# Two Mamba, attention and expert layers in one launch: the first layer's experts for the last two parts of the tokens run as two units of one part

## The chip, the cores and the metric

The kernel runs on one core of a Trainium2 chip. The metric is the device time of one execution in microseconds (us). The engines are named as in the profile: PE (TensorE), DVE (VectorE), ACT (ScalarE), POOL (GpSimd) and SP (the queue that issues most DMAs). Each engine takes its instructions in the order in which they are written, and waits for the others through semaphores.

## The reference

The input is 4 sequences of 1024 tokens with 128 channels, in float32. Two layers follow, each with a mixer and an expert block, every one behind a layer norm and added to its input:

```python
x = x + mamba(layernorm(x))            # 256 inner channels, state of 16, a scan along the sequence
x = x + experts_top2(layernorm(x))     # 8 experts, the two best of each token, W1 128x672, W2 336x128
x = x + linear_attention(layernorm(x)) # 16 heads, running sums that decay along the sequence
x = x + experts_top1(layernorm(x))     # 8 experts, the best one, capacity 256 by order of arrival in groups of 1024

# experts_top2, for expert e: h = x @ W1[e] + b1[e]; a, g = split(h)
#   out += weight(token, e) * ((a * silu(g)) @ W2[e] + b2[e])
```

## The kernel before, in words

The 4096 tokens are cut into NB = 8 **parts** of 512 tokens, two to a sequence. Everything runs in numbered **steps**: each engine has a loop `for t in range(STEPS)`, and at each step it calls the same list of phases, each of which looks up whether it has something to do for some part at that step. Nothing else orders the work: an engine's queue holds, step after step, what the phases wrote, and what stands behind a waiting instruction waits too.

The scan of part b starts at step 15 + 16 b and takes 16 steps, one of the 16 state channels to a step (`inputs_of_scan` and `outputs_of_scan` on POOL, L559 and L567; `scan` and `output_of_scan` on DVE, L1178 and L1186; `decays` on ACT, L707; `add_outputs` on PE, L917). The last scan instruction of part 7 is in step 142. Behind a part's scan come, at fixed distances from its first step: `route` on DVE (the two best experts of each token, and with `slots_of_pairs` a row number for each pair of token and expert), the first layer's experts, attention (`attention`, 19 steps) and the second layer's routing (`moe`, 11 steps, which ends in `dispatch`, four indirect DMAs on POOL, L621).

The first layer's experts run in **units** of two parts, a whole sequence. The pairs of token and expert of a unit are sorted by expert into **tiles** of 128 rows, each expert's rows rounded up to whole tiles, so that the worst case is NTL = (2 x 1024 + 8 x 127) // 128 = 23 tiles, and all 23 always run. POOL scatters the tokens (`experts`, L581: 16 indirect DMAs a unit, two to a step), then there is one tile to a step: SP loads the expert's weights, PE makes gate and up (`gate_up`, L939 and L940), ACT the silu (L795), DVE the product act_s (`gated`, L1305). In groups of GRP = 4 tiles, PE transposes the tokens (fill "xg") and makes the outputs (fill "o", L1003 and L1005), ACT copies these to yo (L785), and SP stores them. Four and ten steps after the last group's outputs POOL gathers the rows of the unit's two parts (L596: 8 indirect DMAs a part, two to a step), and DVE adds them to res (`combine`, L1316), five steps after a part's first gather. The second part's gather waits until the first part is combined, since both go to `got`.

Unit 3, parts 6 and 7, has its tiles in steps 170 to 192, unit 2 in steps 138 to 160. After step 256 the loop ends, and the second layer's experts run for all tokens (`out_y`, L645 is their last line).

PE's short products all go through two PSUM banks in turn, in the order of `side_fills`; each has one reader. `xn_f`, `xg`, `yo`, the act_s ring (AR = 6 tiles), W1 (4 tiles) and W2 (8 tiles) are the rings of the experts. On ACT, silu and tanh belong to one function table and exp and ln to another, and each change between them is a load (L668).

Of the kernel before, what the change touches and what calls it, by code (L numbers as in the profile page):

```python
# [5 lines left out]
P = 128  # L6
ALU = mybir.AluOpType
# [20 lines left out]
def build_program(nc, x, w_in, w_x, w_dt, w_out, cols, router, w1, b1, w2, b2, wqkv, wgate, wao,  # L28
                  wgd, wi, wo, consts, out):
    BATCH, T, D = x.shape  # L30
    H = 512
# [20 lines left out]
    NTL = (2 * T + E * (TR - 1)) // TR  # L52
    GRP = 4
    NG = -(-NTL // GRP)
    MAXT = -(-T // TR)
    W1R, W2R, AR, BCR, UR = 4, 2 * GRP, GRP + 2, 6, 4
# [3 lines left out]
    SCAN0 = 15  # L60
    D_F, D_E, D_C, D_G = 18, 29, 93, 115
    TILE0 = 14
    TILE_AT = [TILE0 + p for p in range(NTL)]
    LOAD_AT = [TILE_AT[p - W1R] + 1 - (2 * N if p < W1R else 0) for p in range(NTL)]
    TOKENS_AT = [TILE_AT[GRP * g] for g in range(NG)]
    OUTS_AT = [TILE_AT[min(GRP * g + GRP, NTL) - 1] + 2 for g in range(NG)]
    GATHER_AT = [OUTS_AT[NG - 1] + 4, OUTS_AT[NG - 1] + 10]
    SOONER = 5
    LAST = 14
# [4 lines left out]
    STEPS = scan_at(NB - 1) + D_G + LAST + 1  # L74

    xT_dram = nc.dram_tensor("bc_scratch", (NB, 2 * N, H), F32, kind="Internal").ap()
    xs_dram = [nc.dram_tensor(f"token_scratch{n}", (NTL * TR, D), F32, kind="Internal").ap() for n in range(2)]
    ys_dram = [nc.dram_tensor(f"expert_scratch{n}", (NTL * TR, D), F32, kind="Internal").ap() for n in range(2)]
# [3 lines left out]
    with ExitStack() as ctx:  # L82
# [44 lines left out]
        tile_no = sb("tile_no", [P, 3 * 8])  # L127
# [23 lines left out]
        xn_f = sb("xn_f", [P, PARTS, NT, D])  # L151
# [28 lines left out]
        st = {n: sb(f"st_{n}", [P, NT, 6]) for n in LN}  # L180
# [11 lines left out]
        pair = sb("pair", [P, PARTS, 2, NT, E])  # L192
        pair_rank = sb("pair_rank", [P, PARTS, 2, NT, E])
# [3 lines left out]
        rk_f = sb("rk_f", [P, PARTS, NT, E])  # L197
        over = sb("over", [P, E, MAXT])
        ntile = sb("ntile", [P, 3, E])
        below = sb("below", [P, NTL, E])  # L200
        emap_f = sb("emap_f", [P, 2, NTL])
        emap = sb("emap", [P, 2, NTL], U32)
        sel = sb("sel", [BK, 2, NTL], BF16)
        slot_f = sb("slot_f", [P, PARTS, 2, NT])
        slot = sb("slot", [P, 2, PARTS, 2, NT], U32)

        res_scale = sb("res_scale", [P, 2, NT])
        d0 = sb("d0", [P, NT, ED])
# [1320 lines left out]
```

## Time and profile before

| | |
|---|---|
| median of 3 runs | 1181.6 us (1179.06 to 1182.51) |
| the profiled execution's own time | 1178.96 us |
| its span, first to last instruction | 1177.2 us |
| busy: PE / DVE / ACT / POOL | 861.5 / 799.6 / 637.7 / 710.9 us |
| granted TensorE clock, mean | 0.837 of full speed |
| table loads on ACT (L668) | 175, 1283 ns each |

The profile is one execution. Its time is its span and 1.8 us around it. Busy shares are a mean over stages that are bound by different things: up to about 820 us scans run, from there to 1126 us only experts, attention and routing of parts whose scan is over, and from 1126 us on the second layer's experts.

### The profile page before, as it was taken

What the parts mean: (1) busy time and instruction counts of PE and PEld (TensorE: products, weight loads), DVE (VectorE), ACT (ScalarE), POOL (GpSimd) and SP (SyncE); (2) the same over time, 40 slices, a digit from 0 to 9 for tenths busy, and PEclk for the clock granted to TensorE, in tenths of its full rate; (3) what the DMA queues carried; (4) which work ended last, traced back from release to release, by engine and by line L of the source; (5) the groups of instructions that cost most, each with busy time, mean ns of one, the idle gap of its engine ahead of it and who ended that gap; (6) DMA issues with size and microseconds to landing.
All of it is one profiled execution on the core that took longest, in us unless ns stands there. A gap on an engine that the chain in (4) does not pass through costs nothing. (4 is left out here: it accounts for less than half of the span.)

```text
span 1177.2 us, 14533 instructions
## 1 busy us (share of the span) xinstructions
PE 861.5 (73%) x4024; PEld 563.0 (48%) x4024; DVE 799.6 (68%) x1741; ACT 637.7 (54%) x1007; POOL 710.9 (60%) x619
## 2 busy tenths in 40 slices
PE   4286786855788998778789977668868798725364
PEld 2032332421346766534557653345767788513254
DVE  5478979886867867677877787995635554656501
ACT  1467374572388889549668864244625364313331
POOL 3697878769866557987847587756106631443133
PEclk9698797986889999888889988678979799756577
DMA  9545434336434666745446555332666465100020
GB/s 283 113 123 127 125 105 123 98 98 178 115 112 119 202 185 192 214 119 149 118 137 177 150 172 184 94 94 81 203 203 200 135 173 168 54 24 12 20 69 27
DMA packets 135377, 155.26 MB, mean 132 GB/s; under 512 B 16070, under 2 KB 85823, under 8 KB 135169
## 3 DMA queue, kind: packets, MB, share of 16 engines
q1 hardware_dynamic: 128208, 138.83, 41.5%
q0 software_dynamic: 7088, 15.51, 4.1%
q8 instruction: 32, 0.52, 0.2%
q14 instruction: 49, 0.39, 0.1%
HBM read 134.35 MB, written 23.25 MB: 134 GB/s over the span
## 5 line engine op out<-in xcount | busy, mean ns | idle before, releaser
L559 POOL TENSOR_TENSOR ring<-chan,ring 128x512 f32<-128x512 f32 x256 | 322.8, 1279 | 167.8 <-DVE ps L1178 89.6
L917 PE MATMUL ps<-ring,consts_s 128*128 128x512 f32 x512 | 299.2, 716 | 83.1 <-POOL ring L567 82.9
L668 ACT ACT_TABLE_LOAD x175 | 224.5, 1283 | 57.4 <-PE ps L957 16.6
L707 ACT ACTIVATE ps<-chan,neg_a 128x512 f32<-128x512 f32 x256 | 175.7, 690 | 135.0 <-DVE ring L1186 66.4
L939 PE MATMUL ps<-xgT,w_s 128*112 128x128 f32 x1104 | 202.8, 310 | 49.1 <-DVE act_s L1305 25.4
L917 PEld LDWEIGHTS ps<-ring,consts_s 128*128 128x128 f32 x512 | 108.6, 228 | 214.3 <-POOL ring L567 110.7
L939 PEld LDWEIGHTS ps<-xgT,w_s 128*112 128x112 f32 x1104 | 168.1, 191 | 73.6 <-issue 31.5
L567 POOL TENSOR_TENSOR ring<-ring 128x512 f32<-128x512 f32 x128 | 164.7, 1287 | 0.4
L940 PE MATMUL ps<-sel,bias_s 72*112 72x128 bf16 x552 | 127.7, 231 | 0.0
L1178 DVE TENSOR_TENSOR_SCAN ring<-ps,carry,ring 128x512 f32<-128x512 f32 x64 | 81.9, 1280 | 65.1 <-ACT ps L707 35.9
L1178 DVE TENSOR_TENSOR_SCAN ring<-ps,ring 128x512 f32<-128x512 f32 x64 | 78.0, 1218 | 47.0 <-ACT ps L707 37.3
L1305 DVE TENSOR_TENSOR act_s<-ps,sg 112x384 f32<-112x384 f32 x92 | 50.8, 552 | 84.1 <-PE ps L940 43.5
L581 POOL DMA_INDIRECT token_scratch<-xn_f,slot x64 | 66.4, 1038 | 51.4 <-DVE slot L1286 35.7
L1186 DVE TENSOR_TENSOR ring<-ps,ring 128x512 f32<-128x512 f32 x128 | 88.5, 692 | 6.5 <-PE ps L917 2.2
L1178 DVE TENSOR_TENSOR_SCAN ps<-ps,ring 128x512 f32<-128x512 f32 x64 | 77.8, 1215 | 20.8 <-ACT ps L707 20.6
L1178 DVE TENSOR_TENSOR_SCAN ps<-ps,carry,ring 128x512 f32<-128x512 f32 x64 | 81.6, 1274 | 7.4 <-ACT ps L707 7.4
L596 POOL DMA_INDIRECT got<-expert_scratch,slot x64 | 67.9, 1061 | 27.1 <-issue 15.7
L940 PEld LDWEIGHTS ps<-sel,bias_s 72*112 72x112 bf16 x552 | 77.0, 139 | 0.0
L1003 PE MATMUL ps<-w_s,act_s 112*128 112x128 f32 x552 | 75.0, 285 | 0.8 <-ACT att L811 0.8
L957 PE MATMUL ps<-nT,w_tap 128*128 128x512 f32 x128 | 67.5, 677 | 10.9 <-ACT chan L753 10.2
L1003 PEld LDWEIGHTS ps<-w_s,act_s 112*128 112x128 f32 x552 | 71.1, 195 | 8.5 <-issue 5.2
L795 ACT ACTIVATE sg<-ps 112x384 f32<-112x384 f32 x92 | 45.1, 490 | 44.4 <-PE ps L940 41.9
(231 smaller groups left out, 1187.5 us busy)
## 6 DMA issues: line engine op xcount, KB each, us to landing
ring<-bc_scratch SPq DMA_DIRECT2D x128, 512.0 KB, 5.7
w_s<-in_w SPq DMA_DIRECT2D x92, 336.0 KB, 3.8
w_s<-in_w SPq DMA_DIRECT2D x92, 168.0 KB, 4.6
xg<-token_scratch SPq DMA_DIRECT2D x20, 256.0 KB, 5.6
expert_scratch<-yo SPq DMA_DIRECT2D x20, 256.0 KB, 5.8
dispatch_scratch<-ring POOLq DMA_DIRECT2D x1, 2064.0 KB, 10.7
chan<-dispatch_scratch SPq DMA_DIRECT2D x8, 258.0 KB, 2.8
res<-in_x SPq DMA_DIRECT2D x8, 256.0 KB, 13.3
```

The source lines that it names most:

```text
L559: G.tensor_tensor(bx[:, g % UR, :], dtu[:, b % 2, h, :], bc[:, m % BCR, 0, :], ALU.mult)\
L567: G.tensor_tensor(hc[:, m % CR, 0, :], hs[:, m % HR, :], bc[:, m % BCR, 1, :], ALU.mult)\
L596: G.indirect_dma_start(out=got[:, c, tt, :], out_offset=None, in_=ys_dram[i % 2], in_offset=bass.IndirectOffsetOnAxis(ap=slot[:, i % 2, pa ...
L668: S.preload_act_table_set(which)
L707: S.activation(dA[:, h, :], dt[:, b % 2, h, :], ACT.Exp, scale=neg_a[:, h, n:n + 1])\
L917: mm(yacc[:, h, :], ident, hc[:, (b * N + n) % CR, h, :], start=False, stop=(n == N - 1)).then_inc(acc_done, 1)
L939: mm(o_, w1_s[:, j % W1R, at:at + IC], tokens, start=True, stop=False)
L940: last = mm(o_, bias_s[:, at:at + IC], which, start=False, stop=True)
L957: last = mm(bank, w_tap[:, s, h * P:(h + 1) * P], nT[:, s:s + H], start=(s == 0), stop=(s == TAPS - 1))
L1003: mm(o_, act_s[:, j % AR, jj * TR:(jj + 1) * TR], w2_s[:, j % W2R, jj, :], start=(jj == 0), stop=False)
L1178: V.tensor_tensor_scan(to, dA[:, h, :], bx[:, g % UR, :], before, ALU.mult, ALU.add)\
L1186: V.tensor_tensor(hc[:, m % CR, 1, :], dA[:, 1, :], bc[:, m % BCR, 1, :], ALU.mult).then_inc(hc_dve, 1)
```

## The change

The units of the first layer's experts are a list now: parts (0, 1), (2, 3), (4, 5), and then part 6 and part 7 alone. A unit of one part has (2 x 512 + 1016) // 128 = 15 tiles, so there are 23 x 3 + 15 x 2 = 99 tiles in place of 92, and 26 groups in place of 24. The steps follow from the list:

| step of | before | after |
|---|---|---|
| tiles of parts 4 and 5 | 138 to 160 | 138 to 160 |
| tiles of part 6 | 170 to 192, with part 7 | 161 to 175 |
| tiles of part 7 | 170 to 192, with part 6 | 176 to 190 |
| scatter of part 6 / part 7 | 156 / 160 | 140 / 156 |
| first gather of part 6 / part 7 | 198 / 204 | 181 / 196 |
| combine of part 6 / part 7 | 203 / 209 | 186 / 201 |
| attention begins, parts 0, 2, 4 | 108, 140, 172 | 108, 140, 172 |
| attention begins, parts 1, 3, 5 | 124, 156, 188 | 119, 151, 183 |
| attention begins, parts 6 / 7 | 204 / 215 | 194 / 205 |
| second routing (`moe`) begins | attention + 22 | attention + 19 |
| second routing of part 7 begins | 237 | 224 |
| steps in all | 257 | 237 |

So the odd parts' attention comes 5 steps sooner too, and every part's second routing 3 steps sooner against its attention. To have room, some buffers are shared (x2n with a buffer of attention, the counts of `slots_of_pairs`, the statistics of the four norms), tokT has a buffer of its own, and the ring of act_s has 5 tiles in place of 6, so that tile j on DVE waits for the outputs of tile j - 5.

```diff
-    W1R, W2R, AR, BCR, UR = 4, 2 * GRP, GRP + 2, 6, 4
+    W1R, W2R, AR, BCR, UR = 4, 2 * GRP, GRP + 1, 6, 4
-    D_F, D_E, D_C, D_G = 18, 29, 93, 115
-    TILE0 = 14
-    TILE_AT = [TILE0 + p for p in range(NTL)]
-    GATHER_AT = [OUTS_AT[NG - 1] + 4, OUTS_AT[NG - 1] + 10]
-    SOONER = 5
+    UNITS = [(0, 1), (2, 3), (4, 5), (6,), (7,)]
+    NTL = [(2 * H * len(unit) + E * (TR - 1)) // TR for unit in UNITS]
...
+    SCAN0, D_F = 15, 18
+    ROUTED, TILE_STEP, OUTS_STEP, GATHER_STEP, COMBINE_STEP = [], [], [], {}, {}
+    for unit, ntl in zip(UNITS, NTL):
+        ROUTED.append(scan_at(unit[-1]) + D_F + 11)
+        first_tile = ROUTED[-1] + NT * len(unit) + 6
+        if TILE_STEP:
+            first_tile = max(first_tile, TILE_STEP[-1] + 1)
+        OUTS_STEP += [first_tile + min(m + GRP, ntl) - 1 + 2 for m in range(0, ntl, GRP)]
+        TILE_STEP += [first_tile + m for m in range(ntl)]
+        for m, b in enumerate(unit):
+            GATHER_STEP[b] = OUTS_STEP[-1] + 4 + 6 * m
+            COMBINE_STEP[b] = GATHER_STEP[b] + 5
...
+    for b in range(NB):
+        ATT.append(max([COMBINE_STEP[b] + 1] + [at + 11 for at in ATT[-1:]]))
+    MOE = [at + 19 for at in ATT]
...
-        x2n = sb("x2n", [P, NT, D])
-        x2nT = tokT = sb("x2nT", [P, H])
+        x2nT = sb("x2nT", [P, H])
+        tokT = sb("tokT", [P, H])
+        x2n = num.rearrange("p (t d) -> p t d", d=D)
...
+            def scatter(u, k):
+                if not 0 <= k < len(UNITS[u]) * NT:
+                    return
+                b, tt = UNITS[u][k // NT], k % NT
+                if k == 0:
+                    pool.wait_ge(slot_ready, u + 1)
...
+            def gather(b, tt):
+                if not 0 <= tt < NT:
+                    return
+                u = UNIT_OF[b]
+                if tt == 0:
+                    wait_last_two(pool, yo_stored, u)
+                    if b:
+                        pool.wait_ge(combined, 2 * b)
...
-                    if part == PARTS - 1:
-                        slots_of_pairs(i)
+                    if b == UNITS[u][-1]:
+                        slots_of_pairs(u)
...
                     if j >= AR:
                         wait_outputs_of(dve, j - AR)
```

Three places of the queues show how instructions move.

DVE, from the last tiles of parts 4 and 5 on (act_s is `gated`; st_moe, var_moe the second routing; att, rden attention). Before:

```order
L1305 TENSOR_TENSOR act_s<-ps,sg 112x384 x3
L1135 BN_STATS st_moe<-res 128x6 x4
L1138 BN_AGGR mv_moe<-st_moe 128x2 x4
L1376 TENSOR_SCALAR var_moe<-mv_moe 128x4
L1377 TENSOR_SCALAR var_moe<-mv_moe 128x4
L1334 SCALAR_TENSOR_TENSOR att<-att 128x512
L1337 SCALAR_TENSOR_TENSOR att<-att 128x512
L1340 SCALAR_TENSOR_TENSOR att<-decay,carry_kv,att 128x512
```

Another 36 rows stand ahead of the next act_s. In the changed kernel, from the last two tiles of parts 4 and 5 on:

```order
L1335 TENSOR_TENSOR act_s<-ps,sg 112x384 x2
L1375 TENSOR_SCALAR rden<-ps 128x64
L1377 RECIPROCAL rden<-rden 128x64
L1379 SCALAR_TENSOR_TENSOR att<-decay,carry_kv,att 128x512
L1382 COPY carry_kv<-att 128x1
L1151 SCALAR_TENSOR_TENSOR rt_moe<-r_moe 128x8
L1152 SCALAR_TENSOR_TENSOR rt_moe<-var_moe,rt_moe 128x8
L1153 SCALAR_TENSOR_TENSOR rstd_moe<-rt_moe,r_moe 128x8
L1413 TENSOR_SCALAR res_scale<-rstd_moe 128x4
L1414 SCALAR_TENSOR_TENSOR res_scale<-mv_moe,rstd_moe 128x4
L1181 TENSOR_SCALAR rows<-res,mv_moe,rstd_moe 128x128 x4
L1335 TENSOR_TENSOR act_s<-ps,sg 112x384 x3
```

The stretch without tiles is gone: part 6's tiles follow part 5's, with attention and routing of earlier parts between them.

POOL, the last four steps of the scan of part 7 (got is a gather, token_scratch a scatter, dispatch_scratch `dispatch`, ring the scan). Before:

```order
L559 TENSOR_TENSOR ring<-chan,ring 128x512 x2
L596 DMA got<-expert_scratch,slot 128x128 x2
L567 TENSOR_TENSOR ring<-ring 128x512
L621 DMA dispatch_scratch<-rows,sidx 2048x258 x4
L559 TENSOR_TENSOR ring<-chan,ring 128x512 x2
L596 DMA got<-expert_scratch,slot 128x128 x2
L567 TENSOR_TENSOR ring<-ring 128x512
```

and in the changed kernel:

```order
L591 TENSOR_TENSOR ring<-chan,ring 128x512 x2
L614 DMA token_scratch<-xn_f,slot 2944x128 x2
L629 DMA got<-expert_scratch,slot 128x128 x2
L599 TENSOR_TENSOR ring<-ring 128x512
L591 TENSOR_TENSOR ring<-chan,ring 128x512 x2
L614 DMA token_scratch<-xn_f,slot 2944x128 x2
L629 DMA got<-expert_scratch,slot 128x128 x2
L599 TENSOR_TENSOR ring<-ring 128x512
```

Two scatters stand in each of the four steps that had two gathers, and the four dispatches have gone up by three steps.

POOL, the last gathers. Before:

```order
L605 TENSOR_TENSOR att<-att 128x512
L609 TENSOR_TENSOR att<-att 128x512
L596 DMA got<-expert_scratch,slot 128x128 x4
L612 TENSOR_TENSOR att<-att 128x512
L596 DMA got<-expert_scratch,slot 128x128 x6
L621 DMA dispatch_scratch<-rows,sidx 2048x258 x4
L596 DMA got<-expert_scratch,slot 128x128 x6
```

and in the changed kernel:

```order
L638 TENSOR_TENSOR att<-att 128x512
L642 TENSOR_TENSOR att<-att 128x512
L645 TENSOR_TENSOR att<-att 128x512
L629 DMA got<-expert_scratch,slot 128x128 x8
L654 DMA dispatch_scratch<-rows,sidx 2048x258 x4
L638 TENSOR_TENSOR att<-att 128x512
```

Behind the last tile only 8 gathers are left, those of part 7, ahead of the dispatch.

## Rows read from the trace of the kernel before

**Rows 1.** Page, part 1: busy time, share of the span, instructions.
```profile
PE 861.5 (73%) x4024; PEld 563.0 (48%) x4024; DVE 799.6 (68%) x1741; ACT 637.7 (54%) x1007; POOL 710.9 (60%) x619
```

**Rows 2.** Stretches after the scan: length, busy us by engine, granted clock, DMA.
```profile
820.00:904.00 84.00, 68.89 (x548) 64.30 (x547) 40.91 (x160) 38.66 (x62) 17.62 (x17) 0.90 0.62 184
904.00:927.00 23.00, 16.81 (x82) 13.37 (x82) 15.21 (x64) 9.92 (x19) 18.88 (x18) 0.70 0.49 148
927.00:1015.00 88.00, 79.13 (x638) 73.76 (x637) 43.22 (x150) 42.18 (x70) 20.62 (x19) 0.94 0.54 155
1015.00:1055.00 40.00, 15.36 (x48) 8.72 (x46) 21.89 (x88) 10.92 (x21) 24.48 (x23) 0.58 0.14 41
1055.00:1126.00 71.00, 26.16 (x96) 17.98 (x96) 42.79 (x193) 21.11 (x41) 19.67 (x18) 0.57 0.05 14
```

**Rows 3.** Line L1305 (one per tile) in 865:905, then in 926:1011.
```profile
L1305 DVE TENSOR_TENSOR act_s<-ps,sg x10: 544/558/558, 865.2 to 904.1; 112x384 f32<-112x384 f32 x10
...
L1305 DVE TENSOR_TENSOR act_s<-ps,sg x23: 524/557/559, 926.7 to 1010.1; 112x384 f32<-112x384 f32 x23
```

**Rows 4.** Timeline of PE: four tiles' outputs, four transposes, one tile.
```profile
820.46 0.83 PE L1003 MATMUL ps<-w_s,act_s 112*128 112x128 f32 x6
...
823.54 0.60 PE L901 MATMUL ps<-consts_s,x2n 128*128 128x128 f32 x4
823.98 0.38 PE L939 MATMUL ps<-xgT,w_s 128*112 128x128 f32 x2
...
825.85 1.93 PE L917 MATMUL ps<-ring,consts_s 128*128 128x512 f32 x4
```

**Rows 5.** Chain that ended last, in order of time, 1010:1060: the last gathers.
```profile
1018.22 0.35 POOL got L596
...
1031.15 1.15 DVE res L1316 x4
...
1034.32 0.36 POOL got L596
...
1041.31 0.98 POOL dispatch_scratch L621
...
1051.76 1.15 DVE res L1316 x4
...
1054.11 0.88 DVE st_moe L1135 x4
```

**Rows 6.** The same chain, 1095:1130: between attention and routing of part 7.
```profile
1102.55 0.08 DVE tot L1402
...
1105.74 0.78 DVE st_moe L1135 x4
```

**Rows 7.** Timelines of DVE and POOL, last steps of the scan, and one later scatter.
```profile
794.09 1.27 DVE L1178 TENSOR_TENSOR_SCAN ring<-ps,carry,ring 128x512 f32<-128x512 f32 x1
794.48 1.04 POOL L596 DMA_INDIRECT got<-expert_scratch,slot  x1
...
810.08 1.28 DVE L1178 TENSOR_TENSOR_SCAN ring<-ps,carry,ring 128x512 f32<-128x512 f32 x1 [5.47 <-POOL ring L567]
...
816.23 1.27 POOL L567 TENSOR_TENSOR ring<-ring 128x512 f32<-128x512 f32 x1
...
896.61 0.98 POOL L581 DMA_INDIRECT token_scratch<-xn_f,slot  x1 [0.30 <-issue]
```

**Rows 8.** Timeline of DVE: first and last of the 13 rows of slots_of_pairs.
```profile
883.37 0.22 DVE L1269 TENSOR_TENSOR over<-cum_f,over_at 128x64 f32<-128x64 f32 x1
...
886.41 0.23 DVE L1295 TENSOR_SCALAR sel<-emap_f,bias_of 72x23 bf16<-72x23 f32 x1
```

**Rows 9.** Timelines, a tile whose product will wait for outputs after the change.
```profile
376.31 0.56 DVE L1305 TENSOR_TENSOR act_s<-ps,sg 112x384 f32<-112x384 f32 x1 [0.24 <-ACT sg L795]
...
380.30 0.60 ACT L785 ACTIVATE yo<-ps 128x512 f32<-128x512 f32 x1 [2.02 <-PE ps L1005]
...
381.87 1.23 DVE L1178 TENSOR_TENSOR_SCAN ps<-ps,ring 128x512 f32<-128x512 f32 x1 [2.33 <-ACT ps L707]
```

More of the change, by code:

```diff
@@ L71, in scan_at @@
+    TILES = [range(sum(NTL[:u]), sum(NTL[:u + 1])) for u in range(NU)]
+    GROUPS = [[TILES[u][m:m + GRP] for m in range(0, NTL[u], GRP)] for u in range(NU)]
+    NG = [len(groups) for groups in GROUPS]
+    GROUP = [tiles for groups in GROUPS for tiles in groups]
+    UNIT_GROUPS = [range(sum(NG[:u]), sum(NG[:u + 1])) for u in range(NU)]
+    GROUP_OF = {j: g for g, tiles in enumerate(GROUP) for j in tiles}
+    MOST = max(NTL)
+    MAXT = MOST_PARTS * H // TR
+    SCAN0, D_F = 15, 18
     def scan_at(b):
@@ new lines, in experts @@
+            def experts(t):
+                for u in range(NU):
+                    for g in UNIT_GROUPS[u]:
+                        if t == TOKENS_STEP[g] - 4:
+                            load_tokens(u, g)
+                for j, at in enumerate(LOAD_STEP):
+                    if t == at:
+                        load_weights(j)
+                for u in range(NU):
+                    for g in UNIT_GROUPS[u]:
+                        if t == OUTS_STEP[g] + 2:
+                            store_outputs(u, g)
@@ L629, in _ @@
                         inputs_of_scan(b, k)
-                for i, k in batches_at(t, D_E):
-                    experts(i, k)
-                for b, k in parts_at(t, D_C):
+                for u, k in units_at(t):
+                    scatter(u, k)
+                for b in range(NB):
+                    gather(b, t - GATHER_STEP[b])
+                for b, k in attention_at(t):
                     attention(b, k)
@@ L853, in _ @@
                     route(b, k)
-                for i, k in batches_at(t, D_E):
-                    experts(i, k)
+                experts(t)
                 for b, k in parts_at(t, 1):
@@ L991, in make @@
                     last = mm(bank[:, P:P + NT * E], ones_b[:, :], flat, start=True, stop=True)
-                elif name[0:2] == "xg":
-                    g = int(name[2:])
-                    j = b * NG + g
-                    pe.wait_ge(xg_loaded[j % 2], j // 2 * 16 + 16)
-                    last = transposes(lambda m: xg[:, j % 2, m, :], bank, TR, len(group(g)))
-                elif name[0] == "o" and name != "out":
-                    for m, p_ in enumerate(group(int(name[1:]))):
-                        j = b * NTL + p_
+                elif name == "xg":
+                    pe.wait_ge(xg_loaded[b % 2], b // 2 * 16 + 16)
+                    last = transposes(lambda m: xg[:, b % 2, m, :], bank, TR, len(GROUP[b]))
+                elif name == "o":
+                    owner = next(n for n in range(NU) if b in UNIT_GROUPS[n])
+                    for m, j in enumerate(GROUP[b]):
                         pe.wait_ge(act_ready, j + 1)
@@ L1457, in _ @@
                         scan(b, k, 0)
[L1458 to L1459 removed]
+                combine(t)
                 for b, k in parts_at(t, -SCAN0):
```

351 lines of the change are left out of this document (163 added, 188 removed).

## The prediction

> **What bounds the kernel now.** I read the page first: PE is busy for 73% of the span, no other engine for more [rows 1], so no engine bounds all of it and each stage has to be read by itself. While scans run, up to about 820 us, the change touches little; its place is what follows. So the second view is the table of stretches [rows 2]. From 820 to 904 us the rest of the tiles of parts 4 and 5 keep PE busy for 69 of 84 us. From 904 to 927 no tile runs, PE has 16.8 us of work and its granted clock is 0.70 of full speed, a mean of its two levels of 1.2 and 2.4 GHz. From 927 to 1015 the 23 tiles of parts 6 and 7 fill PE to 79.1 of 88 us (0.90) at a clock of 0.94: this stretch is bound by PE and by the silu that it waits for. From 1015 to 1126 PE has 41.5 us of work in 111, and no engine has more than 64.7 (DVE): what is left there is one chain of short instructions.
>
> Third, the line that occurs once per tile [rows 3]. The last tile of parts 4 and 5 is at 904.1, the first of parts 6 and 7 at 926.7, the last at 1010.1: 22.6 us without tiles, then 22 intervals of 3.79 us, 106.0 in all. The ten tiles before, beside routing, come at intervals of 4.32 us. Fourth, the chain that ended last [rows 5]: part 6's gather begins at 1018.2, its combine at 1031.2; only then part 7's gather begins, at 1034.3, and its combine is over at 1054.1. Attention and the second routing of parts 6 and 7 follow.
>
> **The sum**, against the profiled execution's own 1178.96 us.
>
> *The tiles, +12.* Seven tiles are added and the gap of 22.6 us goes, so 106.0 us become 30 intervals. At the pace of parts 6 and 7 that is 30 x 3.79 = 113.7, or +8. PE's work tells it another way. One tile is 1.87 us of gate and up (823.98 to 825.85), 0.77 of outputs (four in 820.46 to 823.54) and 0.11 of transposes (four in 0.44 us), 2.75 in all [rows 4]. PE's busy time in 904 to 1015 is 16.8 + 79.1; the first, if it ran at a clock of 0.94 in place of 0.70, would be 12.5. With 7 x 2.75 = 19.3 that makes 110.9 us, which at a busy share of 0.90 takes 123 in place of 111: +12 [rows 2]. Upper bound: the pace of the tiles before, 30 x 4.32 = 129.6, +24 [rows 3]. I take +12, since it counts the attention and routing work that the gap held and that now lies between tiles. The added loads (14 of weights, 2 of tokens) and 2 stores go through SP beside DMAs that are busy for 0.54 of that stretch [rows 2], at the same number per tile, so they cost nothing while that holds.
>
> *The last gather, -20.* Behind the last tile stands only part 7's gather. What goes is 1034.3 to 1054.1, 19.8 us, the whole second round of gather and combine [rows 5]. The four dispatches in it (the last at 1041.3) now stand behind the gather and are hidden by its landing and combine. What is late next is DVE: before this combine it has eight steps of part 5's attention, part 4's routing and part 6's norm to get through. It has the same time for them as part 6's combine has now, 1010.1 to 1031.2 = 21 us. From 1055 to 1126 us such steps, 211 to 247, take 71 / 36 = 2.0 us each [rows 2], so eight need 16. At 3 us each the gain would be 3 us less, so the ends are -20 and -17.
>
> *The end of the chain, -3.* Part 6's rank block (1102.55 to 1105.74, 3.2 us [rows 6]) stands between the last row of part 7's attention and its routing. It moves up to two steps ahead of that row, where DVE waits for PE and ACT. Between 0, if it lengthens attention instead, and -3; I take -3, as DVE is busy for only 42.8 of these 71 us [rows 2].
>
> *The last steps of the scan, +2.* POOL gets part 6's 8 scatters in steps 140 to 143, 1.0 us each with 0.3 between them [rows 7], 10.4 us, and loses the 4 dispatches of step 140, 5.2 us, to step 137. POOL's last product there ends at 817.5, and PE uses it only from 825.9 on [rows 4, 7]: 8.3 us of cover for a net 5.2. If that cover goes, they cost 5. DVE gets `slots_of_pairs` once more, 13 rows in 3.3 us [rows 8], but it loses 5.5 us of waiting for POOL at 810.1 [rows 7], as the dispatches of step 140 stand ahead of the product that it waits for. Bounds: -5 (that wait goes, the rest is hidden) and +14 (10.4 and 3.3 both lie on the path). I take +2, near the middle, since of the two covers one is shown and the other moved.
>
> The Trainium skill speaks against these scatters (SBUF — State Buffer, "A bandwidth-pool intuition that's wrong (but worth ruling out)"): a DMA issued by GpSimd beside a VectorE copy takes about 3.1 us in place of 0.62, since descriptors cannot be written while VectorE holds the shared port. By its figures 8 scatters would cost an estimated 20 us more, and the sum would be +14. The trace does not agree: the indirect DMA at 794.5, beside the DVE's scan, took 1.04 us, and the one at 896.6 took 0.98 [rows 7].
>
> *The shorter ring of act_s, +3.* In each unit of two parts five products (tile 5, 9, 13, 17, 21) must wait for the outputs that PE makes just behind that tile. In the scan that is ten times, and the scan's own instructions on DVE stand behind the wait. In [rows 9] the product ran at 376.3 and would wait until 380.3, 4.0 us. But ACT copies the same outputs in the same step ahead of the step's second exponential, so the second scan came at 381.9 anyway, after 2.33 us of waiting. The product, the first scan (1.23 us like the second) and the second from 380.3 on put that at 382.1: 0.2 to 0.3 us. Ends: 0.3, and 4.0 - 2.3 = 1.7 where only that wait absorbs; no gain, since it only adds a wait. I take 0.3 x 10. After the scan the wait only lets PE's next gate run first.
>
> *The odd parts' attention, 0.* Inside the scan only part 1's attention (5 steps sooner) and the routing of parts 0 and 1 (3 and 8) move. It is the same work in other steps, less than one part's chain; I put 4 us either way into the range. The shared buffers add no wait that I can find: their writers and readers stand in the same order on DVE.
>
> Together +12 - 20 - 3 + 2 + 3 = -6: 1173 us by the profiled execution. The median of the runs, 1181.6, is 2.6 above it, which would give 1175.6; I forecast **1174 us**.
>
> **The rivals.**
>
> *The tiles run at 4.3 us (slower).* Attention of two parts and two routings now lie between the 30 tiles, and each of their exponentials makes ACT change its table and back between two silus; PE's gate then waits. For it: the ten tiles before 904 [rows 3]. Against it: those lie in a stretch that also routes part 7 and restarts after a wait for weights, while parts 6 and 7 had attention beside them too, at 3.79. Above 124 / 30 = 4.1 us a tile (106 + 20 + 3 - 5 = 124) nothing of the gain is left. At 4.32 it is +24 in place of +12: 1186 us, or more. Chance 0.14.
>
> *The scan pays (slower).* The act_s wait costs 1.7 ten times and POOL's and DVE's additions lie on the path: +17 + 14 in place of +5, 1200 us; half of it, 1187. For it: DVE did wait for POOL at 810.1 [rows 7]. Against it: the covers above. Chance 0.06.
>
> *Scatters beside DVE take three times as long (slower).* 8 x 2 us more on POOL, of which 3 us are covered: +13, 1187 us. [Rows 7] show 1.04 against 0.98. Chance 0.03.
>
> *The gather is not what ends last (no change).* If part 5's attention takes 3 us a step once tiles run into it, the end is later by 3, and with a tile at 4.0 (+2) and the 3 us of the last term not gained, the time is 1182; anything near it is no difference. That the steps do not bring the tiles forward, because part 6's weights or tokens come late, ends here too. Chance 0.17.
>
> *Better than the sum.* Tiles at 3.79 (-4) and the POOL wait gone (-7): 1163 us. Chance 0.10.
>
> **How the numbers follow.** The forecast has 0.50. A measurement of this kernel tells about 0.3%, 3.5 us, from no change. Faster: 0.50 + 0.10 = 0.60. Same: 0.17. Slower: 0.14 + 0.06 + 0.03 = 0.23. The range goes from 1162, with the better case, to 1189, which holds the first and third of the slower cases and half of the second. The likeliest case's own range is 1168 to 1178.
>
> **What would show it.** In the profile after: no gap between tile 69 and tile 70; 30 intervals of about 3.9 us there, PE busy for 0.9 of them at a clock above 0.9; one round of 8 gathers behind the last tile, with its combine some 24 us behind it; about 71 us from there to the second layer's experts; and the end of the scan within some 5 us of 817. It would be wrong if a tile takes 4.1 us or more, if DVE reaches the last combine later than the gathers land, or if the scan ends over 10 us later.

## The result and the profile after

The changed kernel takes 1193.06 us (median of 4 runs, 1188.04 to 1199.04) against 1180.33 of the kernel before (4 runs, 1177.68 to 1182.51): ratio 1.0111, 95% interval 1.0057 to 1.0165. It is slower by 13 us; 1174 with a range up to 1189 was forecast. The profiled execution of after took 1194.69 us, its span is 1192.9, against 1178.96 and 1177.2.

PE still has the most to do, 73% of the span, with the 182 more matmul records of seven tiles (page, part 1; compare [rows 1]):

```profile
PE 867.5 (73%) x4206; PEld 574.8 (48%) x4206; DVE 814.8 (68%) x1762; ACT 650.1 (54%) x1024; POOL 708.2 (59%) x619
```

The stretches of after, cut where its own work ends: from the scan's last step to the last tile of parts 4 and 5, then the 30 tiles of parts 6 and 7, from the last tile to the last combine, and from there to the last dispatch (columns as in [rows 2]):

```profile
816.00:924.00 108.00, 83.90 (x606) 73.72 (x604) 48.24 (x167) 44.84 (x68) 28.00 (x27) 0.87 0.53 156
924.00:1040.00 116.00, 102.45 (x868) 95.72 (x869) 59.23 (x205) 55.61 (x93) 38.84 (x37) 0.99 0.64 179
1040.00:1064.50 24.50, 15.11 (x62) 9.67 (x60) 19.12 (x84) 11.98 (x22) 12.74 (x12) 0.65 0.15 40
1064.50:1139.00 74.50, 26.95 (x96) 19.55 (x96) 49.21 (x199) 20.80 (x41) 22.37 (x20) 0.57 0.05 14
```

The second and third are what was forecast: 30 tiles in 116 us with PE busy for 0.88 at a clock of 0.99, and 24.5 us from the last tile to the last combine in place of 44. The first is not: the 23 tiles of parts 4 and 5 are the same tiles in the same steps, and their last one, at 904.1 in [rows 3], is at 924.0 now. The fourth took 69.7 before.

The last gather itself (timelines of POOL and DVE of after, compare [rows 5]): one round of 8 indirect DMAs, and behind it part 4's rank block on DVE, then the combine.

```profile
1047.45 1.03 POOL L629 DMA_INDIRECT got<-expert_scratch,slot  x1 [1.67 <-issue]
...
1056.59 1.00 POOL L629 DMA_INDIRECT got<-expert_scratch,slot  x1 [0.30 <-issue]
...
1059.03 0.17 DVE L1431 COPY tot<-cum 128x8 f32<-128x8 f32 x1
...
1062.21 2.31 DVE L1345 SCALAR_TENSOR_TENSOR res<-got,tokw,res 128x128 f32<-128x128 f32 x8
1064.56 0.69 DVE L1397 TENSOR_TENSOR res<-res,ps 128x512 f32<-128x512 f32 x1
```

The same two rows in before:

```profile
1049.19 1.00 POOL L596 DMA_INDIRECT got<-expert_scratch,slot  x1 [0.30 <-issue]
...
1051.76 2.31 DVE L1316 SCALAR_TENSOR_TENSOR res<-got,tokw,res 128x128 f32<-128x128 f32 x8 [12.00 <-DMA got<-expert_scratch,slot]
```

There the combine waited 12.0 us for the gathers; now no row shows such a wait, and DVE came to the combine with its own work. Before, the combine began 1.6 us after the last gather on POOL ended (1050.19 to 1051.76); by the same 1.6 us the rows would have been there at about 1059.2 now, an estimate, so DVE came some 3 us late. The row at 1064.56 is the last of part 5's attention, in the same step as the last combine (201); before, it stood three steps ahead of it (206 and 209).

### The profile page after: what moved, and what is told of

Its sections match the earlier page's. It is cut to its first block and busy times, and to the rows that moved or that the text cites. A ratio compares the mean times of both kernels' runs of the same rounds, so it can differ in the third digit from the quotient of the medians.

```text
span 1192.9 us, 15050 instructions
## 1 busy us (share of the span) xinstructions
PE 867.5 (73%) x4206; PEld 574.8 (48%) x4206; DVE 814.8 (68%) x1762; ACT 650.1 (54%) x1024; POOL 708.2 (59%) x619
## 5 line engine op out<-in xcount | busy, mean ns | idle before, releaser
L948 PE MATMUL ps<-ring,consts_s 128*128 128x512 f32 x512 | 294.4, 706 | 83.2 <-POOL ring L599 83.2
L971 PE MATMUL ps<-xgT,w_s 128*112 128x128 f32 x1188 | 215.7, 307 | 65.6 <-DVE act_s L1335 41.8
L703 ACT ACT_TABLE_LOAD x181 | 232.2, 1283 | 52.7 <-PE ps L989 12.4
L971 PEld LDWEIGHTS ps<-xgT,w_s 128*112 128x112 f32 x1188 | 178.2, 189 | 94.1 <-DVE act_s L1335 46.2
L1335 DVE TENSOR_TENSOR act_s<-ps,sg 112x384 f32<-112x384 f32 x99 | 54.7, 553 | 140.6 <-PE ps L1036 91.2
L972 PE MATMUL ps<-sel,bias_s 72*112 72x128 bf16 x594 | 136.2, 229 | 0.0
L1208 DVE TENSOR_TENSOR_SCAN ring<-ps,ring 128x512 f32<-128x512 f32 x64 | 77.9, 1217 | 49.0 <-ACT ps L742 34.2
L972 PEld LDWEIGHTS ps<-sel,bias_s 72*112 72x112 bf16 x594 | 81.8, 138 | 0.0
L1033 PE MATMUL ps<-w_s,act_s 112*128 112x128 f32 x594 | 79.6, 283 | 0.0
L1033 PEld LDWEIGHTS ps<-w_s,act_s 112*128 112x128 f32 x594 | 75.7, 193 | 6.3 <-issue 5.5
L828 ACT ACTIVATE sg<-ps 112x384 f32<-112x384 f32 x99 | 48.4, 489 | 54.1 <-PE ps L972 53.0
L989 PE MATMUL ps<-nT,w_tap 128*128 128x512 f32 x128 | 62.5, 635 | 10.5 <-ACT chan L788 9.8
```

What stands on the lines that cost most here:

```text
L703: S.preload_act_table_set(which)
L948: mm(yacc[:, h, :], ident, hc[:, (b * N + n) % CR, h, :], start=False, stop=(n == N - 1)).then_inc(acc_done, 1)
L971: mm(o_, w1_s[:, j % W1R, at:at + IC], tokens, start=True, stop=False)
L972: last = mm(o_, bias_s[:, at:at + IC], which, start=False, stop=True)
L1033: mm(o_, act_s[:, j % AR, jj * TR:(jj + 1) * TR], w2_s[:, j % W2R, jj, :], start=(jj == 0), stop=False)
L1208: V.tensor_tensor_scan(to, dA[:, h, :], bx[:, g % UR, :], before, ALU.mult, ALU.add)\
```

## The experiments

Fifteen kernels ran. One table holds what they gave. The ratio is to the kernel before in runs on the same chip. The stretches are those of the profiled execution, from row to row: "scan" is the start of the last step's second scan row (us), A from there to act_s of the last tile of parts 4 and 5, B from there to the last act_s, C to the end of the last combine, D to the start of the last dispatch. What follows D takes 52 to 54 us in all. B holds 23 tiles and a gap in before, e1, e9, e10 and e13, and 30 tiles in the rest.

| run | median us | ratio (95%) | scan | A | B | C | D |
|---|---|---|---|---|---|---|---|
| before | 1180.33 | | 811.3 | 92.9 | 106.0 | 43.9 | 69.7 |
| after | 1193.06 | 1.0111 (1.0057, 1.0165) | 816.2 | 107.8 | 115.9 | 24.6 | 74.7 |
| e1 | 1181.33 | 1.0017 (0.9990, 1.0045) | 815.1 | 93.1 | 105.1 | 44.1 | 69.5 |
| e2 | 1187.44 | 1.0097 (1.0060, 1.0135) | 810.1 | 107.4 | 114.6 | 24.7 | 74.2 |
| e3 | 1197.50 | 1.0165 (1.0129, 1.0200) | 824.6 | 94.1 | 113.3 | 25.0 | 86.0 |
| e6 | 1195.17 | 1.0135 (1.0092, 1.0179) | 820.6 | 95.9 | 111.4 | 25.1 | 86.7 |
| e8 | 1186.57 | 1.0050 (1.0023, 1.0077) | 821.3 | 97.6 | 113.9 | 24.6 | 74.2 |
| e9 | 1194.45 | 1.0128 (1.0094, 1.0163) | 814.1 | 89.6 | 105.1 | 44.0 | 86.0 |
| e10 | 1200.22 | 1.0168 (1.0132, 1.0204) | 815.3 | 105.4 | 114.1 | 40.3 | 72.1 |
| e11 | 1191.59 | 1.0099 (1.0064, 1.0134) | 810.8 | 111.4 | 113.9 | 24.7 | 74.3 |
| e12 | 1172.03 | 0.9917 (0.9892, 0.9943) | 818.9 | 94.5 | 113.8 | 24.6 | 74.3 |
| e13 | 1170.47 | 0.9902 (0.9876, 0.9928) | 811.0 | 88.0 | 104.6 | 44.0 | 69.9 |
| e14 | 1190.18 | 1.0078 (1.0046, 1.0109) | 813.2 | 105.2 | 116.6 | 24.6 | 75.1 |
| e15 | 1191.33 | 1.0093 (1.0060, 1.0127) | 820.8 | 99.4 | 125.9 | 24.6 | 74.5 |
| e16 | 1173.81 | 0.9955 (0.9934, 0.9977) | 807.6 | 92.4 | 114.0 | 24.6 | 77.9 |
| e17 | 1180.60 | 1.0000 (0.9976, 1.0024) | 818.1 | 90.9 | 113.9 | 24.6 | 75.1 |
| e19 | 1187.68 | 1.0081 (1.0054, 1.0108) | 814.3 | 106.0 | 113.9 | 24.6 | 74.4 |

The "scan" column also holds what differs from run to run: at step 111 the profiled executions lie between 3.5 us ahead of that of before and 9 behind, also where nothing is edited up to there. Only changes of the scan's last steps against its earlier ones are read from it, taken on the same second rows: from step 111 to the last step (142) before took 233.8 us, from step 139 on 19.6. Two profiled executions are far above their kernel's median: that of e12 (1181.16) and that of e15 (1200.36). e16 is e12 up to step 201, so its profile (1172.33) stands in for e12's up to there.

### First theories: the ring, or the earlier steps

In after, DVE sits idle in front of act_s for 91.2 us, 20 times, until PE's outputs (L1036) are done (the group of the line that runs once per tile). Before, no such wait ended with the outputs; 43.5 us, 10 times, ended with gate and up (L940):

```profile
L1335 DVE TENSOR_TENSOR act_s<-ps,sg x99: 524/556/559, 350.5 to 1039.9; 112x384 f32<-112x384 f32 x99
its engine sat idle before it (us, times) until:
  PE ps L1036: 91.2, 20
```

Theory 1 made that wait, and so the shorter ring, the cause; theory 2 the earlier attention and routing.

**e1**, before with the short ring: `AR = GRP + 1`.

> Edit: the kernel before with the ring of gated activations (act_s) at 5 in place of 6, nothing else. Theory 1 (the shorter ring costs most of what was lost up to the last tile of parts 4 and 5, some 10 to 15 us, because gated rows wait for the outputs of the tile 5 back, and the attention of earlier parts waits behind them on DVE): 10 to 15 us slower than before, so 1190 to 1195, with act_s of tile 69 at 914 to 919 in place of 904.1 and more DVE idle time at act_s ended by the outputs' matmuls (84 us before, 141 us in the changed kernel). Theory 2 (the attention and routing of parts that now lie 3 to 8 steps earlier cost it): within 3 us of before, act_s of tile 69 within 3 us of 904. My prediction had put this price at 3 us.

**e2**, after with the long one: `AR = GRP + 2`.

> Edit: the changed kernel with the ring of gated activations back at 6. Theory 1: 10 to 15 us faster than the changed kernel, so 1178 to 1183, about as the kernel before, tile 69's act_s at 909 to 914 in place of 924. Theory 2: within 3 us of the changed kernel, 1190 to 1196, tile 69 still at 920 or later.

**e3**, after with the old steps (and e6, the same with the ring of 6):

```diff
-        ATT.append(max([COMBINE_STEP[b] + 1] + [at + 11 for at in ATT[-1:]]))
-    MOE = [at + 19 for at in ATT]
+        ATT.append(max([COMBINE_STEP[b] + 1] + [at + 16 for at in ATT[-1:]]) - (5 if b == NB - 1 else 0))
+    MOE = [at + 22 for at in ATT]
```

> Edit: the changed kernel (units of 2, 2, 2, 1, 1 and ring of 5) with attention and routing of all parts at the steps of the kernel before (16 apart, part 7's five sooner, routing 22 behind attention). Theory 1: tile 69's act_s within 5 us of 924, whole time within 5 us of the changed kernel (the last parts' attention is in the same order on each engine, whatever the step number, except where other work lies between). Theory 2: tile 69 back at 906 to 912, and 12 us or more faster than the changed kernel, 1176 to 1182, unless the later steps cost something behind the last combine, which the stretch from there to the end shows apart (128 us in the changed kernel, 123 before).

> Edit: the changed kernel with both undone: ring of 6, attention and routing at the old steps. What is left of the change is the units of 2, 2, 2, 1, 1 with the buffers they share. Theories 1 and 2 both: tile 69's act_s at 904 to 910; 30 intervals of 3.9 us behind it, 24 us from the last tile to the last combine, 120 to 125 us from there to the end: 1170 to 1180. If it stays over 1188, neither theory holds and the loss is in the units themselves: start-up, the later slots of the scan's end, or the buffers that are now shared.

Theory 1 fell. In e1 the same idle time appears (91.4 us, 19 times) and the ratio is 1.0017, with no difference inside its interval; A and B do not move. In e2, A is 107.4 as in after. The idle time came and the time hardly changed: idle time in front of an instruction is no price. Theory 2 held for A alone (94.1 and 95.9) and fell for the whole: the old steps put 11.3 us on D in e3 against after and 12.6 in e6 against e2, and the scan's last steps became later (24.5 us from step 139 on, 19.4 in after and e2). The mistake behind all four expectations was to take the parts of the loss as independent.

### What the long wait had covered

**e9**, before with attention and routing of parts 6 and 7 eleven steps later (and six more steps in all):

```diff
-            sooner = SOONER if begin >= D_C else 0
-            return [(b, t - scan_at(b) - begin + (sooner if b == NB - 1 else 0)) for b in range(NB)]
+            sooner = {NB - 2: -11, NB - 1: SOONER - 11} if begin >= D_C else {}
+            return [(b, t - scan_at(b) - begin + sooner.get(b, 0)) for b in range(NB)]
```

> Edit: the kernel before with attention and routing of parts 6 and 7 eleven steps later (215 and 226), so that part 6's attention no longer lies in the 44 us between the last tile and the last combine; tiles, ring and gathers as they were. Theory 3: 12 to 17 us slower than before (1190 to 1196), all of it behind the last combine: 124 to 130 us from there to the last instruction in place of 112, while the 44 us stay 42 to 44. If that wait of 44 us covered nothing: within 4 us of before.

**e8**, after with ring 6 and old steps for parts 0 to 4 only:

```diff
+        ATT.append((108, 124, 140, 156, 172, 183, 194, 205)[b])
+    MOE = [at + (22 if at < 172 else 19) for at in ATT]
```

> Edit: the changed kernel with the ring of 6; attention of parts 0 to 4 at the steps of the kernel before (108, 124, 140, 156, 172, routing 22 behind for parts 0 to 3), parts 4 (routing) to 7 as in the changed kernel. The first runs have felled theories 1 and 2: the ring is worth some 5 us, and the old steps only move about 13 us from the tiles of parts 4 and 5 (107 to 96 us) to the stretch behind the last combine (117 to 130 us). Theory 3 (cover): one part's attention and routing costs 11 to 15 us wherever the tiles or the tail are what ends last, and is free only beside a wait; the 44 us from the last tile to the last combine of the kernel before were such a wait and held it, so shortening that wait by 19 us brings it out elsewhere. By theory 3 this kernel is within 4 us of the one with ring 6 and the new steps (1187): the tiles of parts 4 and 5 back at 94 to 97 us, but the 30 intervals of the last two units at 117 to 122 us in place of 115. Theory 4 (only attentions 11 steps apart disturb each other, at the tiles of parts 4 and 5): that stretch 94 to 97 us, the rest as it was, 1174 to 1179.

**e10**, after with ring 6 and `UNITS = [(0, 1), (2, 3), (4, 5), (6, 7)]`.

> Edit: the changed kernel with the four pairs of the kernel before and the ring of 6, so that of the change only the earlier steps are left (odd parts' attention 5 steps sooner, all routing 3 to 8 sooner) and the shared buffers. Theory 3: work moves out of the free wait behind the last tile into the tiles of parts 4 and 5: 10 to 15 us more there (103 to 108 in place of 93), at most 5 us less behind the last combine, so 6 to 12 us slower than before, 1184 to 1190. If earlier steps are a plain exchange of place (as much won later as is lost there): within 3 us of before.

The stretches C and D of e9 (columns as above):

```profile
1009.00:1053.00 44.00, 14.20 (x63) 9.51 (x61) 22.62 (x83) 9.21 (x18) 24.42 (x23) 0.60 0.13 38
1053.00:1139.00 86.00, 33.46 (x106) 22.23 (x106) 44.48 (x212) 25.78 (x49) 19.28 (x18) 0.56 0.04 11
```

C is still 44 us, and D is 86.0 in place of 69.7: the wait behind the last tile had held the first steps of part 6's attention, and without them there the kernel is 1.28% slower. So the 44 us were not idle. The edit moved eleven steps, and only the first five (204 to 208) lay ahead of the last combine, so not all of the 16 us need be what the wait had covered. Theory 3, that a part's attention costs 11 to 15 us wherever no wait covers it, holds behind the last combine, with somewhat more (e9, e3, e6: 16 to 17 us). It does not hold beside the tiles of parts 6 and 7: in e8 part 5's attention is five steps sooner than in e6, and B grew from 111.4 to 113.9, not to 117. In e8, A was 9.8 us shorter than in e2, but the scan's last step came 6.0 us later against step 111 (242.2 in place of 236.2), so the time hardly moved. In e10 the sign was right and the size (6 to 12 us) too small: the steps cost 20 us, 12.5 in A and 8.1 in B. The shared buffers are in e10 too, and no run has them by themselves; in e17, which has them with the units, the old steps and later scatters, A is 90.9, below the 92.9 of before.

### GpSimd's queue at the scan's last steps

In e6 and e8 the scan's last step came 8.6 and 8.4 us later, against step 111, than in the kernel before; 4.9 of them fall behind step 139 (24.5 in place of 19.6). POOL in e6, and the row of DVE that waits for it:

```profile
805.39 1.06 POOL L654 DMA_INDIRECT dispatch_scratch<-rows,sidx  x1 [0.17 <-issue]
...
810.33 2.50 POOL L591 TENSOR_TENSOR ring<-chan,ring 128x512 f32<-128x512 f32 x2
812.99 1.02 POOL L614 DMA_INDIRECT token_scratch<-xn_f,slot  x1 [0.17 <-issue]
814.31 0.98 POOL L614 DMA_INDIRECT token_scratch<-xn_f,slot  x1 [0.30 <-issue]
815.60 1.04 POOL L629 DMA_INDIRECT got<-expert_scratch,slot  x1 [0.30 <-issue]
816.94 1.01 POOL L629 DMA_INDIRECT got<-expert_scratch,slot  x1 [0.31 <-issue]
817.98 1.27 POOL L599 TENSOR_TENSOR ring<-ring 128x512 f32<-128x512 f32 x1
```

```profile
819.45 1.28 DVE L1208 TENSOR_TENSOR_SCAN ring<-ps,carry,ring 128x512 f32<-128x512 f32 x1 [10.37 <-POOL ring L599]
```

The product at 817.98 frees the ring that the scan writes, and stands behind four dispatches of part 0, two scatters of part 6 and two gathers of part 3. Before, this wait was 5.47 us [rows 7], without the scatters: the 4.9 us are the difference. Four runs moved pieces of that queue four steps on; part 3's combine on DVE moves with its gathers:

```diff
-                    scatter(u, k)
+                    scatter(u, k - (4 if u == 3 else 0))
-            GATHER_STEP[b] = OUTS_STEP[-1] + 4 + 6 * m
+            GATHER_STEP[b] = OUTS_STEP[-1] + 4 + 6 * m + (4 if b == 3 else 0)
```

**e11**: e2 and the scatters.

> Edit: the changed kernel with the ring of 6 and the scatters of part 6 four steps later on GpSimd's queue (144 to 147 in place of 140 to 143), so behind the scan's last steps. In the run of the units alone, VectorE stood 10.4 us before the scan's last step for GpSimd, whose queue held two scatters, two gathers and four dispatches ahead of the product that it waits for (5.5 us in the kernel before, without the scatters). If the scatters delay the scan's end and that reaches the tiles: 2 to 5 us faster than the kernel with ring 6 (1187), 1182 to 1185, last step of the scan at 805 to 809 in place of 810. If other work sets the start of the tiles behind: within 1.5 us of it.

**e17**: e8 and the scatters.

> Edit: the hybrid kernel (ring 6, old steps for parts 0 to 4) with part 6's scatters alone four steps later, part 3's gathers left at 140 to 143. The pair of both moves was worth 14.6 us, the move of the gathers alone 10 us in the kernel before. If what the scatters add to GpSimd's queue at the scan's end is worth the rest: 3 to 6 us faster than the hybrid (1186.6), 1180 to 1184, scan's last step 3 to 6 us earlier against its other steps. If the queue is only relieved when both go: within 1.5 us of the hybrid.

**e12**: e8, the scatters and the gathers with their combine.

> Edit: the hybrid kernel (ring 6, attention of parts 0 to 4 at the old steps) with part 6's scatters and part 3's gathers four steps later on GpSimd's queue (144 to 147 in place of 140 to 143). In the hybrid the scan ended at 821 (811 before), its last step behind 10 us of two scatters, two gathers and four dispatches. If that queue sets the scan's end and the tiles behind follow it: 8 to 12 us faster than the hybrid (1186.6), 1175 to 1179, scan's last step at 808 to 812, which would be level with the kernel before or better by up to 3 us. If the tiles of parts 4 and 5 are set by something else: scan's end earlier, the stretch from there to tile 69 longer by as much, 1184 to 1188.

**e13**: before, with part 3's gathers and combine alone four steps later.

```diff
-                    tt = k - GATHER_AT[part]
+                    tt = k - GATHER_AT[part] - (4 if (i, part) == (1, 1) else 0)
-                    if k != GATHER_AT[part] + 5:
+                    if k != GATHER_AT[part] + 5 + (4 if (i, part) == (1, 1) else 0):
```

> Edit: the kernel before with part 3's gathers and combine four steps later (144 to 147 and 149), so that GpSimd's queue holds only the dispatches at the scan's last steps, where VectorE waited 5.5 us. If that queue sets the scan's end: 3 to 6 us faster than before, 1173 to 1176, scan's last step at 805 to 808. If the tiles behind it are set by something else: within 1.5 us of before.

With the old steps the scatters are worth 0.50% (1.0050 to 1.0000, 6 us, as expected; from step 139 the scan takes 19.6 us again) and the gathers with their combine 0.83% more; in the kernel before, the gathers with their combine give 0.98%, twice the most that was expected, and e12 gained 14.5 us on e8 where 8 to 12 were expected. The last step of e13's scan, from DVE's timeline, no longer waits for POOL:

```profile
809.83 1.28 DVE L1178 TENSOR_TENSOR_SCAN ring<-ps,carry,ring 128x512 f32<-128x512 f32 x1 [1.04 <-ACT ps L707]
```

Its last step gained 5.2 us on step 139, and A fell from 92.9 to 88.0. The first is the queue; how much of the second comes from the combine, four steps later on DVE, no run shows. e11 ended in its second branch: with the new steps the scatters' move did bring the scan's last step 4.0 us sooner against step 111 (232.2 in place of 236.2), but A was 4.0 us longer (111.4), and the time was the same (1.0097 to 1.0099). There the scan's end does not set when the tiles behind it are done.

### The earlier steps beside the tiles of parts 4 and 5

**e14**: e2 with part 1's routing at 146 again.

```diff
-    MOE = [at + 19 for at in ATT]
+    MOE = [at + (27 if at == 119 else 19) for at in ATT]
```

> Edit: the changed kernel with ring 6 and part 1's routing at its old step, 146 in place of 138, so that its rank block and dispatches no longer meet part 2's k and q at steps 145 to 148 (there the tiles took 6.4, 6.5 and 7.2 us in place of 4.1, 4.8 and 5.1). If that meeting costs the 6 us: tile 69 at 100 to 102 us behind the scan's last step in place of 107, 4 to 7 us faster than the kernel with ring 6 (1187). If part 3's attention (five steps sooner, steps 154 to 160) is what costs the stretch: within 2 us of it, 106 or more.

**e15**: e2 with part 3's attention at 156 again.

```diff
-        ATT.append(max([COMBINE_STEP[b] + 1] + [at + 11 for at in ATT[-1:]]))
+        ATT.append(max([COMBINE_STEP[b] + 1] + [at + 11 for at in ATT[-1:]]) + (5 if b == 3 else 0))
```

> Edit: the changed kernel with ring 6 and part 3's attention at its old step, 156 in place of 151, and nothing else. If its five steps sooner cost the tiles of parts 4 and 5 (steps 154 to 160 took 36 us in place of 27): tile 69 at 98 to 101 us behind the scan's last step in place of 107, the 30 intervals behind it 1 to 3 us longer, 3 to 8 us faster than the kernel with ring 6 (1187). If part 1's routing is what costs it: within 2 us of it.

**e19**: e2 with the clear queue of e12, so that only the steps differ from e12.

> Edit: the changed kernel with ring 6, its own steps for attention and routing, and the same clear queue (part 6's scatters and part 3's gathers four steps later). Beside the hybrid with the clear queue (1172.0) it differs in the steps of parts 1 to 3's attention and routing alone. If these earlier steps cost the tiles of parts 4 and 5 by themselves: 8 to 13 us slower than that, 1180 to 1185, tile 69 at 103 to 108 us behind the scan's last step in place of 94.5. If they cost only together with the full queue: within 3 us of 1172.

e19 settles the steps: 1.0081 against 0.9917, 15.7 us between the medians, more than the 8 to 13 expected. A is 106.0 us against 94.5 in e12 and 92.4 in e16. One place shows how. Timelines of ACT and PE in after, in step 145, where part 1's routing meets part 2's k and q:

```profile
834.89 1.28 ACT L703 ACT_TABLE_LOAD   x1
836.18 0.23 ACT L877 ACTIVATE d<-d 128x32 f32<-128x32 f32 x1
836.43 1.28 ACT L703 ACT_TABLE_LOAD   x1
837.72 0.49 ACT L828 ACTIVATE sg<-ps 112x384 f32<-112x384 f32 x1
838.23 1.28 ACT L703 ACT_TABLE_LOAD   x1
839.53 0.60 ACT L841 ACTIVATE att<-ps 128x512 f32<-128x512 f32 x1
840.02 0.59 ACT L842 ACTIVATE att<-ps 128x512 f32<-128x512 f32 x1
```

```profile
835.28 0.42 PE L971 MATMUL ps<-xgT,w_s 128*112 128x128 f32 x2
...
835.59 1.93 PE L1044 MATMUL ps<-x2nT,wqkv_s 128*128 128x512 f32 x4
840.67 0.21 PE L1071 MATMUL ps<-oh_b,upper_b 128*128 128x32 bf16 x1 [3.14 <-ACT att L842]
840.71 0.19 PE L1072 MATMUL ps<-oh_b,ones_b 128*128 128x32 bf16 x1
840.77 0.74 PE L971 MATMUL ps<-xgT,w_s 128*112 128x128 f32 x2
```

And the same place without the routing: ACT in before, and PE in e14.

```profile
829.17 0.49 ACT L795 ACTIVATE sg<-ps 112x384 f32<-112x384 f32 x1 [0.25 <-PE ps L940]
829.68 1.28 ACT L668 ACT_TABLE_LOAD   x1
831.10 0.60 ACT L810 ACTIVATE att<-ps 128x512 f32<-128x512 f32 x1
```

```profile
834.30 1.93 PE L1044 MATMUL ps<-x2nT,wqkv_s 128*128 128x512 f32 x4
836.07 0.38 PE L971 MATMUL ps<-xgT,w_s 128*112 128x128 f32 x2
```

The table load between silu and k is there in both. The routing's exponential (L877) adds two ahead of the silu, one to its own table and one back. So the silu, and k and q behind it, come late, the rank fill (L1071), next in turn for one of the two side banks, waits 3.14 us for its bank, and the next tile's gate stands behind it on PE. Then the granted clock is low:

```profile
830.00:837.60 7.60, 7.53 (x47) 5.21 (x45) 5.55 (x26) 3.77 (x5) 0.00 (x0) 1.00 0.91 250
837.60:840.70 3.10, 0.03 (x1) 0.04 (x2) 0.56 (x1) 3.06 (x6) 0.00 (x0) 0.81 0.74 217
840.70:847.20 6.50, 6.50 (x36) 6.50 (x37) 3.35 (x17) 2.66 (x4) 0.00 (x0) 0.56 0.01 3
```

In e2 the tiles of steps 145 to 147 took 6.4, 6.5 and 7.2 us; in e14, without that meeting, 4.1, 4.8 and 5.2, as in before (4.1, 4.8, 5.1). In e19 they took 6.4, 5.9 and 6.8 and in e12 as in before, so this one place is 5.0 of the 11.5 us between their A; the rest was not followed row by row. But e14 won only 2.2 us in A: where the routing then meets part 3's attention, the tiles of steps 155 and 156 took 3.0 us more than in e2. Its ratio, 1.0078, is inside e2's interval. In e15, A fell by 8 us as expected, and the time did not: its profiled execution, 1200 us in a row of 1186.6 to 1202.1, has 125.9 us in B. So neither step alone is the cause; taken back with all the other shifts of parts 0 to 3 (e12 against e19) they are worth the 15.7 us.

### The end

**e16**: e12 with the routing of parts 5 and 6 later.

```diff
-    MOE = [at + (22 if at < 172 else 19) for at in ATT]
+    MOE = [at + (22 if at < 172 or at == 194 else 21 if at == 183 else 19) for at in ATT]
```

> Edit: the hybrid kernel with the clear queue, and at the end routing of part 5 at 204 and of part 6 at 216 in place of 202 and 213 (eleven steps behind part 7's attention, as in the kernel before, in place of eight). If part 6's routing meeting part 7's attention eight steps in costs the 4.5 us that the changed kernel has more from the last combine to the last dispatch (74.5 us, 69.7 before): 69 to 71 us there, 3 to 5 us faster than the hybrid with the clear queue (1172.0), 1167 to 1169. If part 5's attention and routing, left over from behind the tiles, cost it: 73 us or more, 1171 to 1174.

The first branch missed: D became 77.9 us, and the ratio is no better. POOL's dispatches say more. From part 6's first dispatch to part 7's it took 13.4 us in before, 15.5 in after and e12, and 13.4 again in e16, so the meeting of part 6's routing and part 7's attention may well cost 2 us. But part 5's first dispatch comes 21.1 us behind the last combine in before, 27.9 in after and e12, and 36.9 in e16, where part 5's routing was itself two steps later. So most of what makes D longer comes ahead of part 5's dispatch. e16 moved both routings and no run moves part 5's sooner, so the cause is not shown.

## Why the prediction was wrong, by its own steps

From step 111 to the last dispatch the profile of after is 13.0 us longer than that of before: 2.5 up to the scan's last step, 14.9 in A, 9.9 in B, -19.3 in C and 5.0 in D.

*The tiles, +12: right.* B is 115.9 against 106.0, +9.9, at 3.86 us a tile. *The last gather, -20: right as a stretch,* C is 24.6 against 43.9. DVE came to the combine behind part 4's rank block and not behind the gathers, a sign that the prediction had named against itself, at a price that it had put at 3 us and that is some 3 us by the estimate above; that the stretch still came out at the forecast is in part luck.

*The odd parts' attention, 0: the step that failed.* It looked at what moves inside the scan, and put 4 us either way. Inside the scan that was near: from step 119 to 127, beside part 1's attention, the seven profiles that have it at 119 take 64.4 to 66.6 us, the ten others 61.2 to 61.9. What matters lies behind the scan: part 1's routing, whose steps 138 to 148 reach past the scan's last (142), part 3's attention and part 2's routing now fall 8, 5 and 3 steps sooner, beside the tiles of parts 4 and 5, whose stretch A grew by 14.9 us in the profile (e19 against e12: 15.7 us in the time). "The same work in other steps" is no argument where a late bank holds up PE's queue.

*The end of the chain, -3: wrong sign.* D grew by 5.0 us. The piece that the term speaks of, from part 6's first dispatch to part 7's, took 15.5 us in place of 13.4; the rest lies ahead of part 5's dispatch. The prediction took the attention behind the last combine as given; the 44 us had covered a piece of the attention chain (e9), and that a shorter wait covers less would fit, but no run shows it.

*The last steps of the scan, +2.* In the profile the last step lost 2.5 us on step 111, but none behind step 139 (19.4 in place of 19.6), so that the sum agrees with the size is luck. The price depends on the other steps: 6 us with the old ones (e8 to e17), nothing in the time with the new ones (e2 to e11). In after the scatters at 799.61 and 800.93, beside DVE's scan, took 1.02 and 0.98 us. The Trainium skill (SBUF — State Buffer, "A bandwidth-pool intuition that's wrong (but worth ruling out)") gives about 3.1 us in place of 0.62 for a DMA issued by GpSimd beside a VectorE copy; beside the scan the trace shows no such length. What the scatters cost in e8 is their place in the queue.

*The ring, +3: right size,* 0.17% in e1 and 0.14% between after and e2, both within the uncertainty of no change.

The account of the 13 us that the runs allow goes one edit at a time from after to before's level: ring 6 (1.0111 to 1.0097), old steps for parts 0 to 4 (to 1.0050), scatters out of the queue (to 1.0000). The intervals of the first three of these ratios overlap, so the prices of ring and steps are rough. Each price is that of its order: with a clear queue the steps cost 15.7 us, in part since in the full one the new steps also bring the scan's last step 6.0 us sooner (e2 against e8), and with the clear queue 1.8 later (e19 against e12). Of the rivals, "the tiles run at 4.3 us" named the mechanism, table changes between silus that PE's gate then waits for, but at the tiles of parts 6 and 7, which ran at 3.86; it came at those of parts 4 and 5. "The scan pays" named POOL's queue, but priced it by instructions, not by what stands behind them.

So the units win nothing even with the old steps and a clear queue. From A to D, e12 (units) against e13 (pairs), both with a clear queue, is A +6.5 (+4.4 by the profile of e16), B +9.2, C -19.4, D +4.4: +0.7 us, and their ratios, 0.9917 and 0.9902, have intervals that overlap. The 19 us of the gather are paid back whole, or nearly so. e13 and e12 are faster than both kernels; e13, a move of one part's gathers and combine by four steps, is the simpler.

Open: why e14 and e15 each won a stretch and not the time, what makes D longer ahead of part 5's dispatch, what A still costs with the units (e12, e16 against e13), and what moves the early scan by some us from run to run.

## What to carry to other kernels

Before a wait is shortened, list what runs in it: its worth is only the part of it in which nothing else that lies on the path gets done. Work that is moved "to other steps" must be priced by what it meets there, in shared banks, table changes and in-order queues, and not by its length. Where a critical product stands in a queue with work that has time, move that work first: one such move, of eight gathers and their combine by four steps, gained more here than the whole change was meant to.

## Not expected of the hardware

A PE pause of 3.1 us cost about twice its length: in the 6.5 us behind it the granted clock was 0.56 of full speed, near the lower of its two levels (1.2 of 2.4 GHz), and a pair of gate matmuls took 0.74 us in place of 0.42.

Short DVE rows can stretch while POOL multiplies. In after, the second of two rows of one form took 4.47 us, the first 0.17, and it ended with POOL's run of products (timelines of DVE and POOL):

```profile
803.68 0.17 DVE L1152 SCALAR_TENSOR_TENSOR rt_moe<-var_moe,rt_moe 128x8 f32<-128x8 f32 x1
803.88 4.47 DVE L1153 SCALAR_TENSOR_TENSOR rstd_moe<-rt_moe,r_moe 128x8 f32<-128x8 f32 x1
808.38 0.17 DVE L1413 TENSOR_SCALAR res_scale<-rstd_moe 128x4 f32<-128x4 f32 x1
```

```profile
803.56 1.02 POOL L629 DMA_INDIRECT got<-expert_scratch,slot  x1 [0.30 <-issue]
804.60 1.28 POOL L599 TENSOR_TENSOR ring<-ring 128x512 f32<-128x512 f32 x1
805.83 2.49 POOL L591 TENSOR_TENSOR ring<-chan,ring 128x512 f32<-128x512 f32 x2
```

POOL's products ended at 808.32, the row at 808.35. The Trainium skill (SBUF — State Buffer, "SBUF: two separate sides") says that of a VectorE row with two SBUF inputs and a GpSimd one that reads SBUF, whichever starts first holds the shared port pair for its whole instruction, and the other waits. The trace agrees in the end of the row, behind three products in a row; it does not show why the row, which began 0.72 us ahead of the first product and beside an indirect DMA, was not done by then.
